# A Mamba-2 layer with a mixture-of-experts tail: the state projection behind the output projection, and VectorE's step laid out anew

## The chip, the core and the metric

The kernel runs on one core of one Trainium2 chip. The metric is the device time of one execution in microseconds (us), the median of several runs. TensorE (PE in the rows; PEld is its weight load), VectorE (DVE), ScalarE (ACT), GpSimd (POOL) and SyncE (SP, which issues the DMAs) run side by side, each through a list of its own, and wait for each other on semaphores.

## The reference, cut to what matters

The input is (2, 512, 512): two rows of 512 tokens. A layernorm is followed by a Mamba-2 layer with 128 heads of 64 channels, 8 groups, state size 128 and chunks of 128 tokens, then by a second layernorm and a small mixture of LoRA experts. The Mamba part, per head and chunk:

```
hs   = silu(conv4(x @ W_x) + bias);  X = hs * dt;  gate = x @ W_gate
Y_diag = ((C B^T) * L) @ X                       # inside a chunk
states = (B * decay)^T @ X                       # of each chunk
state[c] = chunk_decay * state[c-1] + states[c]  # carried over the chunks
Y_off  = (C @ state[c-1]) * exp(cumsum(A dt))    # from the chunks before
y = (Y_diag + Y_off + D * hs) * silu(gate)
out = rmsnorm_by_group(y) * norm_weight @ W_out
```

## The kernel before

The 8192 channels are cut into 64 tiles of 128 channels (two heads), for each of the two rows of tokens. The groups of eight tiles share one normalisation. B, C and their product are made first, for each row of tokens; then one loop of 67 steps runs over the tiles, and it holds most of the time. In one step every engine works on several tiles at different stages. A step has the tiles `tq, tp, ta, tx, tb, tc`, which are 4, 3, 2, 1, 0 and -1 tiles ahead of the step's own number; a stage whose tile doesn't exist is left out.

TensorE's list of an ordinary step, in the order of before:

- `project_input(tb)` (L916, into `bank_c` and `bank_b`): the chunk states; then `y_diag(tb)` (L927, into `bank_d`).
- `transposes` of `hs` for `tx` (L837, into `bank_c`).
- `project_state(tb)` (L936, into `bank_b`): three products of C with the carried state. It waits for VectorE's `carry`.
- `project_out(tc)` (L951 to L953, twelve matmuls into the four `acc` banks), and for the last tile of a group `squares(tc)` (L961, into `bank_d`).
- `project_gate(ta)` (L828, 12 matmuls into `bank_c`), which waits for ScalarE's `x_dt`; then `project_hs(tp)` (L828, 12 matmuls into `bank_a`).

The order of each engine's list is written out by hand in its `step` function. `done(eng, name, i)` makes an engine wait until tile `i` has passed a stage.

VectorE's list of before: `carry(tb, 1)`, `carry(tb, 2)` (L651, four instructions, read `bank_b`), `tap 1` (L610, a tap of the convolution, reads `bank_a`), the skip term (L690, reads `bank_d`), `tap 2`, the product with Y_off (L700, reads `bank_b`), `tap 3`, the sum (L706), the gating (L713), at a group's end `ms` (L719), `fall_off 0` (L668, a scan over 512 tokens for head 0), the low half of the gated tile `y_lo` (L725), `mix 0` (L673), `fall_off 1`, `mix 1`, and at a group's end `join_group` (L659, four instructions). `tap 1` waits for `first_tap` of ScalarE (L447), the first `carry` for ScalarE's copy of the first state (L467).

ScalarE's list: `first_tap` (L447), the state copy (L467), the high half of the output weights (L471), `x_dec` and `x_dt` by head (L455), `hs` (L488), `y_hi` (L492), the square (L500 or L498), `sg` (L504), and the high half of the next input weights (L441). GpSimd makes the low halves of the weights (L331, L352) and adds the squares (L345); at a group's end it makes `rms` (L358). SyncE loads weights and broadcast rows one or two tiles ahead.

In the changed part of TensorE's list before:

```
                        transposes(hs[:, tx.q, :], bank_c).then_inc(s["tr_pe"], 1)
                    if tb:
                        project_state(tb)
                    if tc:
...
                        project_out(tc)
```

Of the kernel before, what the change touches and what calls it, by code (L numbers as in the profile page):

```python
# [14 lines left out]
def preln_mamba2_moe_kernel(nc, x_d, wmain_d, wbc_d, wdt_d, par_d, bcpar_d, head_d, wo_d,  # L15
# [28 lines left out]
    with ExitStack() as ctx:  # L44
# [99 lines left out]
        def chunks(bank, lo=0, hi=NT):  # L144
            return bank[:, lo * P:hi * P].rearrange("p (c l) -> p c l", l=P)
# [44 lines left out]
        def done(eng, name, i, each=1, part=None):  # L190

            if i >= 0:
                eng.wait_ge(s[name], i * each + (part or each))
# [332 lines left out]
        def _(dve):  # L526
# [31 lines left out]
            for b in range(NB):  # L558
# [45 lines left out]
                def tap(ta, lag):  # L604
                    if lag == 1:
                        done(dve, "u0", ta.i)
                    else:
                        done(dve, "conv", ta.i, 3, lag - 1)
                    hp = par[:, ta.n, :]
                    v.scalar_tensor_tensor(out=u[:, lag:T], in0=bank_a[:, 0:T - lag],  # L610
                                           scalar=hp[:, TAP3 - lag:TAP3 - lag + 1], in1=u[:, lag:T],
                                           op0=ALU.mult, op1=ALU.add).then_inc(s["conv"], 1)
# [50 lines left out]
                def fall_off(ta, i):  # L663

                    if i == 0:
                        dve.wait_ge(s[f"fade_in{ta.q}"], (ta.pair + 1) * 32)
                    done(dve, "mdone", ta.i - 1, 2, i + 1)
                    v.tensor_tensor_scan(fall[:, i], fade_row[:, ta.q, i], ident4[:], 0.0, ALU.mult, ALU.add)\  # L668
                        .then_inc(s["fall_done"], 1)

                def mix(ta, i):
                    done(dve, "fall_done", ta.i, 2, i + 1)
                    v.tensor_tensor(m_t[:, ta.q, i], chunks(fall[:, i]), g_res[:, ta.g], ALU.mult)\  # L673
                        .then_inc(s["mdone"], 1)

                def step(tq, tp, ta, tx, tb, tc):
                    conv = ta and ta.n >= 1
                    if ta and ta.n == 0:

                        dve.wait_ge(s["bc_g_done"], b * NG + NG)  # L680
                        dve.wait_ge(s["dt_done"], b * 3 + 3)
                    if tb:
                        carry(tb, 1)
                        carry(tb, 2)
                    if conv:
                        tap(ta, 1)
                    if tb:
                        done(dve, "ydiag_pe", tb.i)
                        done(dve, "y_gated", tb.i - 1)
                        v.scalar_tensor_tensor(out=y1[:], in0=hs[:, tb.q, :],  # L690
                                               scalar=par[:, tb.n, SKIP:SKIP + 1], in1=bank_d[:],
                                               op0=ALU.mult, op1=ALU.add).then_inc(s["y_skip"], 1)
                    if conv:
                        tap(ta, 2)
                    if tb:

                        done(dve, "yoff_pe", tb.i)
                        done(dve, "y_sum", tb.i - 1)
                        dve.wait_ge(s[f"sdo_in{tb.q}"], (tb.pair + 1) * 32)
                        v.tensor_tensor(y2[:], bank_b[:, P:T], sdo[:, tb.q, :], ALU.mult).then_inc(s["y_off"], 1)  # L700
                    if conv:
                        tap(ta, 3)
                    if tb:
                        done(dve, "y_off", tb.i)
                        done(dve, "y_skip", tb.i)
                        v.tensor_tensor(y1[:, P:T], y1[:, P:T], y2[:], ALU.add).then_inc(s["y_sum"], 1)  # L706

                        done(dve, "y_sum", tb.i)
                        done(dve, "sgate", tb.i)
                        done(dve, "y_hi", tb.i - 1)  # L710
                        done(dve, "y_sq", tb.i - 1)
                        done(dve, "y_lo", tb.i - 1)
                        v.tensor_tensor(yg[:], y1[:], sg[:, tb.q, :], ALU.mult).then_inc(s["y_gated"], 1)  # L713
                    if tc and not tb:

                        layernorm(b + 1, (NB - 1) - b)
                    if tc and tc.g == NG - 1:
                        done(dve, "ssq_pe", tc.group)
                        v.tensor_scalar(ms[:], bank_d[:, 0:NT], 1.0 / (NG * P), EPS, ALU.mult, ALU.add)\  # L719
                            .then_inc(s["ms_done"], 1)  # L720
                    if ta:
                        fall_off(ta, 0)
                    if tb:
                        done(dve, "y_hi", tb.i)
                        v.scalar_tensor_tensor(out=y_split[:, tb.q, 1], in0=yg[:],  # L725
                                               scalar=par[:, tb.n, NORMW:NORMW + 1],
                                               in1=y_split[:, tb.q, 0].bitcast(F32),
                                               op0=ALU.mult, op1=ALU.subtract).then_inc(s["y_lo"], 1)
                    if ta:
                        mix(ta, 0)  # L730
                        fall_off(ta, 1)
                        mix(ta, 1)
                    if tc and tc.g == NG - 1:
                        done(dve, "rms_done", tc.group)
                        done(dve, "out_pe", tc.i)
                        done(dve, "group_done", tc.group - 1, NT)
                        join_group(range(NT))
# [82 lines left out]
        def _(pe):  # L820
# [14 lines left out]
            def transposes(src, dst):  # L835
                for k in range(4):
                    last = v.transpose(dst[:, k * P:(k + 1) * P], src[:, k * P:(k + 1) * P], ident)  # L837
                return last
# [3 lines left out]
            for b in range(NB):  # L842
# [89 lines left out]
                def project_state(tb):  # L932

                    done(pe, "state_done", tb.i, 2 * (NS - 1))
                    for c in range(1, NT):
                        last = v.matmul(bank_b[:, c * P:(c + 1) * P], state[:, c - 1, :],  # L936
                                        c_res[:, tb.g, c * P:(c + 1) * P], start=True, stop=True)
                    last.then_inc(s["yoff_pe"], 1)
# [17 lines left out]
                def squares(tc):  # L956

                    done(pe, "sq_acc", tc.i)
                    done(pe, "y_skip", min(tc.n + 1, NTILE - 1) + tc.i - tc.n)
                    for t in range(NT):  # L960
                        last = v.matmul(bank_d[:, t:t + 1], sqacc[:, t * P:(t + 1) * P], ones[:, 0:1],  # L961
                                        start=True, stop=True)
                    last.then_inc(s["ssq_pe"], 1)

                def step(tq, tp, ta, tx, tb, tc):
                    if tb:

                        if tx:
                            done(pe, "sgate", tx.i)
                        if tb.n == 0:  # L970
                            pe.wait_ge(s["bc_g_done"], b * NG + NG)
                        if tc and tc.g == 0 and tc.n:
                            done(pe, "ms_done", tc.group - 1)
                        project_input(tb)
                        y_diag(tb)
                    if tx:

                        if tx.n == 0:
                            pe.wait_ge(s["bc_b_done"], b * NG + NG)
                        done(pe, "silu", tx.i)  # L980
                        done(pe, "sgate", tx.i)
                        if tb:
                            done(pe, "state_first", tb.i)
                        transposes(hs[:, tx.q, :], bank_c).then_inc(s["tr_pe"], 1)
                    if tb:
                        project_state(tb)
                    if tc:

                        if tc.n == 0:

                            pe.wait_ge(s["bc_conv"], (b * NG + NG) * 6)
                        project_out(tc)
                        if tc.g == NG - 1:
                            squares(tc)
                    if ta and ta.n:

                        done(pe, "x_dt_done", tx.i)
                        project_gate(ta)
                    if tp:

                        done(pe, "conv", tp.i - 1, 3)
                        project_hs(tp)
# [112 lines left out]
```

## Time and profile before

| what | value |
|---|---|
| median of 3 runs | 1734.23 us (1733.46 to 1736.62) |
| profiled execution, its own time | 1737.32 us |
| profiled execution, span | 1735.4 us |
| mean granted TensorE clock | 0.988 of full speed |
| busy: TensorE, VectorE, ScalarE, GpSimd | 96%, 82%, 63%, 39% |
| weight loads of TensorE busy | 79% |

The span is the time from the first to the last instruction of the profiled execution. A matmul's end in the rows is modelled, since matmuls overlap; starts tell more than ends. In a row, `x6` means that six instructions of a kind are merged. A float32 product of 128 by 128 appears as two loads and two matmuls, so the three products of `project_state` are six. An entry in square brackets is idle time of the engine ahead of the instruction, with what ended it. L828 is the line of a helper that both input projections use, so their banks tell them apart.

### The profile page before, as it was taken

How to read it: one execution, taken by the hardware profiler on the slowest of the kernel's cores; microseconds unless marked ns; L12 is line 12 of the kernel's file. 1: busy time of each engine (PE TensorE's matmuls, PEld its weight loads, DVE VectorE, ACT ScalarE, POOL GpSimd, SP SyncE). 2: the span in 40 equal slices, each digit the busy share in tenths (PEclk: the TensorE clock that was granted, in tenths of full speed). 3: DMA queues.
4: the chain of work that ended last, by engine and by line, in shares of the span. 5: the costliest groups of instructions: out<-in, count | busy, mean ns of one | idle time of the engine just before them, and what ended most of it. 6: DMA issues, size and time to landing. Idle time of an engine off the chain costs nothing.

```text
span 1735.4 us, 29053 instructions
## 1 busy us (share of the span) xinstructions
PE 1671.2 (96%) x9720; PEld 1378.2 (79%) x9720; DVE 1416.7 (82%) x2400; ACT 1099.8 (63%) x2959; POOL 684.1 (39%) x424
## 2 busy tenths in 40 slices
PE   6889999999999999999788999999999999999977
PEld 5778888888888888888677888888888888888865
DVE  4788888888888888888767888888888888888885
ACT  4566666666666666666465666666666666666640
POOL 2324434443444344434322344344434443444330
PEclk9999999999999999999999999999999999999999
DMA  3244444544444444442124443454444434444311
GB/s 123 91 141 140 124 129 133 140 129 125 132 139 131 123 133 139 130 125 89 61 64 147 127 141 125 130 131 140 126 128 131 140 124 131 131 140 124 101 54 49
DMA packets 101507, 210.91 MB, mean 122 GB/s; under 512 B 13552, under 2 KB 30576, under 8 KB 101232
## 3 DMA queue, kind: packets, MB, share of 16 engines
q1 hardware_dynamic: 101360, 209.06, 40.0%
q8 instruction: 79, 1.29, 0.3%
q14 instruction: 68, 0.56, 0.1%
HBM read 205.87 MB, written 3.15 MB: 120 GB/s over the span
## 4 chain that ended last, share of the span: by engine, by line
PE 91%; DVE 5%; ACT 2%; issue 1%; DMA 0%; POOL 0%; POOLq 0%; DVEq 0%; ACTq 0%
PE bank_a L828 22%; PE bank_c L828 21%; PE bank_d L927 7%; PE acc L953 6%; PE acc L951 6%; PE acc L952 6%; PE bank_b L936 6%; PE bank_c L837 4%; PE bank_b L916 3%; PE acc L828 3%; PE bank_c L916 2%; PE bank_b L828 1%; PE acc L837 1%; PE bank_d L961 1%; DVE stats L537 1%
## 5 line engine op out<-in xcount | busy, mean ns | idle before, releaser
L331 POOL TENSOR_TENSOR wlo<-wraw,whi 128x1024 fp32r<-128x1024 f32 x128 | 304.5, 2379 | 824.6 <-PE bank_a L828 806.4
L668 DVE TENSOR_TENSOR_SCAN fall<-fade_row,ident 128x512 f32<-128x512 f32 x256 | 311.6, 1217 | 0.1
L651 DVE SCALAR_TENSOR_TENSOR state<-state,chunk_decay,bank_b 128x64 f32<-128x64 f32 x512 | 120.8, 277 | 216.4 <-ACT state L467 211.7
L610 DVE SCALAR_TENSOR_TENSOR u<-bank_a,par,u 128x511 f32<-128x511 f32 (+2 forms) x384 | 284.9, 742 | 0.3
L455 ACT ACTIVATE x_dec<-bank_c,decay 128x64 f32<-128x64 f32 x768 | 171.0, 322 | 95.7 <-PE bank_c L837 95.7
L455 ACT ACTIVATE x_dt<-bank_c,dt_tok 128x64 f32<-128x64 f32 x1024 | 227.8, 377 | 0.0
L828 PE MATMUL bank_a<-xhi,whi 128*128 128x512 f32 x544 | 219.9, 404 | 5.4 <-DVE y L624 5.4
L828 PE MATMUL bank_a<-xlo,whi 128*128 128x512 f32 x544 | 216.9, 399 | 0.0
L828 PE MATMUL bank_c<-xhi,whi 128*128 128x512 f32 x512 | 205.6, 402 | 11.3 <-ACT x_dt L455 11.3
L828 PE MATMUL bank_a<-xhi,wlo 128*128 128x512 f32 x544 | 216.2, 397 | 0.0
L951 PE MATMUL acc<-wo_split,y_split 128*128 128x512 f32 x512 | 211.6, 413 | 1.7 <-DVE y_split L725 1.7
L447 ACT ACTIVATE u<-bank_a,par 128x512 f32<-128x512 f32 x128 | 99.6, 778 | 169.4 <-PE bank_a L828 169.4
L828 PE MATMUL bank_c<-xhi,wlo 128*128 128x512 f32 x512 | 205.3, 401 | 0.0
L828 PE MATMUL bank_c<-xlo,whi 128*128 128x512 f32 x512 | 204.3, 399 | 0.0
L953 PE MATMUL acc<-wo_split,y_split 128*128 128x512 f32 x512 | 201.3, 393 | 0.0
L952 PE MATMUL acc<-wo_split,y_split 128*128 128x512 f32 x512 | 200.1, 391 | 0.0
L673 DVE TENSOR_TENSOR m_t<-fall,g_res 128x512 f32<-128x512 f32 x256 | 186.3, 728 | 4.5
L352 POOL TENSOR_TENSOR wo_split<-woraw,wo_split 128x512 fp32r<-128x512 f32 x128 | 166.2, 1299 | 10.5 <-ACT wo_split L471 10.5
L504 ACT ACTIVATE sg<-bank_c 128x512 f32<-128x512 f32 x128 | 76.5, 598 | 144.1 <-PE bank_c L828 144.1
L345 POOL TENSOR_TENSOR sqacc<-sqacc,sq 128x512 f32<-128x512 f32 x112 | 145.8, 1302 | 32.4 <-ACT sq L500 32.4
L927 PE MATMUL bank_d<-m_t,x_dt 128*64 128x128 f32 x2048 | 140.1, 279 | 0.0
L492 ACT ACTIVATE y_split<-yg,par 128x512 fp32r<-128x512 f32 x128 | 92.7, 724 | 71.8 <-DVE yg L713 71.8
(238 smaller groups left out, 3219.0 us busy)
## 6 DMA issues: line engine op xcount, KB each, us to landing
wraw<-in_wmain_dram SPq DMA_DIRECT2D x128, 512.0 KB, 3.9
fade_row<-fade_scratch SPq DMA_DIRECT2D x256, 256.0 KB, 4.4
woraw<-in_wo_dram SPq DMA_DIRECT2D x128, 256.0 KB, 2.9
sdo<-exp_acs_scratch SPq DMA_DIRECT2D x256, 96.0 KB, 4.1
wraw<-in_wbc_dram SPq DMA_DIRECT2D x16, 512.0 KB, 3.5
xacc<-in_x_dram SPq DMA_DIRECT2D x2, 1024.0 KB, 6.4
out_dram<-xacc SPq DMA_DIRECT2D x8, 256.0 KB, 2.0
c_res<-in_wbase_dram SPq DMA_DIRECT2D x1, 1024.0 KB, 5.5
```

Of the source, the lines that this page charges most:

```text
L331: v.tensor_tensor(wlo[:, tp.q].rearrange("p a k c -> p (a k c)"), wraw[:, tp.q, :], whi[:, tp.q].rearrange("p a k c -> p (a k c)").bitcast ...
L345: v.tensor_tensor(sqacc[:], sqacc[:], sq[:], ALU.add).then_inc(s["sq_acc"], 1)
L352: v.tensor_tensor(wo_split[:, tb.q, 1], woraw[:, tb.q, :], wo_split[:, tb.q, 0].bitcast(F32), ALU.subtract).then_inc(s["wo_lo"], 1)
L455: last = v.activation(out[:, c, ch], bank_c[:, c * P + i * HD:c * P + (i + 1) * HD], ACT.Copy, scale=head_column(table, tile, c, i))
L610: v.scalar_tensor_tensor(out=u[:, lag:T], in0=bank_a[:, 0:T - lag], scalar=hp[:, TAP3 - lag:TAP3 - lag + 1], in1=u[:, lag:T], op0=ALU.mult ...
L668: v.tensor_tensor_scan(fall[:, i], fade_row[:, ta.q, i], ident4[:], 0.0, ALU.mult, ALU.add)\
L673: v.tensor_tensor(m_t[:, ta.q, i], chunks(fall[:, i]), g_res[:, ta.g], ALU.mult)\
L828: last = v.matmul(out, a(k), c(k), start=start and k == 0 and j == 0, stop=stop and k == KC - 1 and j == 2)
L927: last = v.matmul(bank_d[i * HD:(i + 1) * HD, c * P:(c + 1) * P], x_dt[:, c, i * HD:(i + 1) * HD], m_t[:, tb.q, i, c, :], start=True, stop ...
L951: v.matmul(acc[t][:], yhi[:, tok], wohi, start=tc.g == 0, stop=False)
L952: v.matmul(acc[t][:], yhi[:, tok], wolo, start=False, stop=False)
L953: last = v.matmul(acc[t][:], ylo[:, tok], wohi, start=False, stop=tc.g == NG - 1)
```

## The change

On TensorE, `project_state(tb)` goes behind `project_out(tc)` and `squares(tc)` in every step that has a tile `ta`; in the last steps of a row, which have none, it stays ahead. On VectorE the list becomes: `tap 1`, `carry 1`, `carry 2`, `tap 2`, skip term, `tap 3`, `fall_off 0`, product with Y_off, sum, gating, (`ms`), `mix 0`, `fall_off 1`, `y_lo`, `mix 1`, (`join_group`). No instruction is added or taken away.

```diff
+                    if conv:
+                        tap(ta, 1)
                     if tb:
                         carry(tb, 1)
                         carry(tb, 2)
                     if conv:
-                        tap(ta, 1)
+                        tap(ta, 2)
                     if tb:
...
                                                op0=ALU.mult, op1=ALU.add).then_inc(s["y_skip"], 1)
                     if conv:
-                        tap(ta, 2)
+                        tap(ta, 3)
+                    if ta:
+                        fall_off(ta, 0)
                     if tb:
...
                         v.tensor_tensor(y2[:], bank_b[:, P:T], sdo[:, tb.q, :], ALU.mult).then_inc(s["y_off"], 1)
-                    if conv:
-                        tap(ta, 3)
-                    if tb:
                         done(dve, "y_off", tb.i)
...
                     if ta:
-                        fall_off(ta, 0)
+                        mix(ta, 0)
+                        fall_off(ta, 1)
                     if tb:
                         done(dve, "y_hi", tb.i)
...
                     if ta:
-                        mix(ta, 0)
-                        fall_off(ta, 1)
                         mix(ta, 1)
...
-                    if tb:
+                    if tb and not ta:
+
                         project_state(tb)
                     if tc:
...
                         if tc.g == NG - 1:
                             squares(tc)
+                    if tb and ta:
+                        project_state(tb)
```

## Rows read from the trace of the kernel before

**Rows 1.** The page: share of the last chain by engine

```profile
PE 91%; DVE 5%; ACT 2%; issue 1%; DMA 0%; POOL 0%; POOLq 0%; DVEq 0%; ACTq 0%
```

**Rows 2.** Waits, whole run: us in total, times, longest us

```profile
PEld bank_c L837 <- issue: 21.6, 126, 0.2
...
PEld bank_c L828 <- ACT x_dt L455: 12.2, 4, 3.6
...
PEld bank_b L936 <- DVE state L651: 8.8, 20, 1.9
```

**Rows 3.** Last chain, 600 to 630 us: start, us, what

```profile
606.24 0.45 PE bank_b L916 x4
...
608.29 0.77 PE bank_b L936 x6
...
611.83 2.81 PE bank_c L828 x12
```

**Rows 4.** One ordinary step: its us, busy us of PE, PEld, DVE, ACT, POOL; PE's clock

```profile
606.11:617.54 11.43, 11.43 (x71) 9.46 (x70) 9.41 (x16) 7.82 (x22) 4.86 (x4) 1.00 0.47 133
```

**Rows 5.** A line's matmuls: duration ns min/median/max, first and last start

```profile
L905 PE MATMUL bank_d<-c_res,hs x64: 275/275/275, 42.7 to 922.0; 128*128 128x128 f32 x64
```

**Rows 6.** Waits of TensorE's loads, 125 to 815 and 956 to 1648 us

```profile
PEld bank_b L936 <- DVE state L651: 1.8, 7, 0.3
...
PEld bank_b L936 <- DVE state L651: 2.5, 9, 0.3
```

**Rows 7.** Timeline, VectorE, one ordinary step: start, us, instruction

```profile
607.09 0.98 DVE L651 SCALAR_TENSOR_TENSOR state<-state,chunk_decay,bank_b 128x64 f32<-128x64 f32 x4 [1.92 <-ACT state L467]
607.99 0.75 DVE L610 SCALAR_TENSOR_TENSOR u<-bank_a,par,u 128x511 f32<-128x511 f32 x1
608.65 0.74 DVE L690 SCALAR_TENSOR_TENSOR y<-hs,par,bank_d 128x512 f32<-128x512 f32 x1
...
611.09 0.55 DVE L706 TENSOR_TENSOR y<-y 128x384 f32<-128x384 f32 x1
611.67 0.69 DVE L713 TENSOR_TENSOR yg<-y,sg 128x512 f32<-128x512 f32 x1
612.28 1.22 DVE L668 TENSOR_TENSOR_SCAN fall<-fade_row,ident 128x512 f32<-128x512 f32 x1
613.42 0.72 DVE L725 SCALAR_TENSOR_TENSOR y_split<-yg,par,y_split 128x512 fp32r<-128x512 f32 x1
...
614.66 1.22 DVE L668 TENSOR_TENSOR_SCAN fall<-fade_row,ident 128x512 f32<-128x512 f32 x1
615.91 0.69 DVE L673 TENSOR_TENSOR m_t<-fall,g_res 128x512 f32<-128x512 f32 x1
```

**Rows 8.** Timeline, ScalarE and GpSimd, the same step

```profile
606.10 2.37 POOL L331 TENSOR_TENSOR wlo<-wraw,whi 128x1024 fp32r<-128x1024 f32 x1 [6.57 <-PE bank_a L828]
606.11 0.78 ACT L447 ACTIVATE u<-bank_a,par 128x512 f32<-128x512 f32 x1 [1.32 <-PE bank_a L828]
...
609.52 1.78 ACT L455 ACTIVATE x_dt<-bank_c,dt_tok 128x64 f32<-128x64 f32 x8
609.67 1.30 POOL L352 TENSOR_TENSOR wo_split<-woraw,wo_split 128x512 fp32r<-128x512 f32 x1
...
614.67 0.60 ACT L504 ACTIVATE sg<-bank_c 128x512 f32<-128x512 f32 x1 [1.03 <-PE bank_c L828]
```

**Rows 9.** Timeline, TensorE and VectorE, at a group's end

```profile
576.30 0.95 PE L961 MATMUL bank_d<-ones,sqacc 128*128 128x1 f32 x8
...
581.61 2.72 DVE L659 SCALAR_TENSOR_TENSOR xacc<-acc,rms,xacc 128x512 f32<-128x512 f32 x4
```

**Rows 10.** Timeline, GpSimd and VectorE, in the first steps of a row of tokens

```profile
98.42 3.10 POOL L331 TENSOR_TENSOR wlo<-wraw,whi 128x1024 fp32r<-128x1024 f32 x1 [8.45 <-PE bank_a L828]
99.42 2.65 DVE L673 TENSOR_TENSOR m_t<-fall,g_res 128x512 f32<-128x512 f32 x1
```

**Rows 11.** Timeline, TensorE, in the last steps of the first row of tokens

```profile
827.46 0.94 PE L936 MATMUL bank_b<-c_res,state 128*128 128x128 f32 x6 [1.65 <-DVE state L651]
```

## The prediction

> **What bounds the kernel now.** I read the page's chain first: TensorE holds 91% of the chain that ended last [rows 1]. One ordinary step, cut out by the windows view, shows why: 11.43 us long, TensorE busy for all of it at the full clock of 2.4 GHz, VectorE for 9.41, ScalarE for 7.82 [rows 4]. So a step lasts as long as TensorE's list, and an edit pays only if that list loses time. The table of waits comes next. VectorE's `carry` waits 1.92 us a step for ScalarE's state copy [rows 7], but that engine has time to spare. Of TensorE's own waits two touch the change: its loads wait for VectorE's `carry` ahead of `project_state`, 8.8 us in 20 times [rows 2], and for the input gate's `x_dt`, 12.2 us in 4 times, which is the start of the rows of tokens [rows 2].
>
> The table of waits hides the larger part, since it leaves out short idle times. The chain in order of time shows it. Four instructions of L916 take 0.45 us, 0.112 each; six of the same size in L936 take 0.77, where six times 0.112 is 0.67 [rows 3]. The missing 0.10 us is in the first of them: the last `carry` ends at 607.09 + 0.98 = 608.07 [rows 7], so the load of L936 can't be hidden behind the transposes ahead of it. The transposes themselves end on the chain at 608.29 and L936 follows at once [rows 3], but its first matmul has its weights to wait for. That products behind transposes need not pay this is seen in L905, which also follows transposes, behind waits long met: all 64 of its matmuls take 275 ns, with no long first one [rows 5].
>
> **TensorE's part of the change.** In the same units:
>
> 1. The transposes are followed by `project_out`, whose inputs (`wo_lo`, `y_lo`) are of the step before. If its first load hides as L905's does, it starts on the chain at 608.29. It takes 611.83 - 609.06 = 2.77 [rows 3], so ends at 611.06.
> 2. `project_state` comes next, six at 0.112, 0.67, to 611.73. Its load hides behind a 0.23 us matmul. `carry` must be done by then; below it ends at 608.6, 2.4 us early.
> 3. `project_gate` starts at 611.73 in place of 611.83. It also waits for `x_dt`, done at 609.52 + 1.78 = 611.30 [rows 8], unchanged, as ScalarE starts it off the transposes. Its first load leads the matmul by at most one matmul, 2.77 / 12 = 0.23, so 0.2 us of cover are left.
>
> So 0.10 us a step. Of the 64 steps of a row with a `tb`, the first has no `tc`, so nothing moves past anything (its later `carry` lies under the up to 3.6 us for which the gate waits for `x_dt` [rows 2]); the last two have no `ta`; and the gain of the one before them is swallowed by VectorE's pace (below). That leaves 60 steps a row, 120 in all, and 120 x 0.10 = 12 us. The bounds: 0.10 is all that is there; if the first load of L951 stays exposed as L936's is, it is 0. I take the whole, by L905.
>
> In the step behind a group's end, four instructions of `join_group`, 2.72 us [rows 9], push `carry` back. The waits in the two stretches of steady steps are 16, together 4.3 us [rows 6]; a part of each, between 0 and the exposed 0.10, is already counted; I take 0.07 (an estimate, since a short idle time of a load is partly hidden), so 4.3 - 16 x 0.07 = 3.2 us more, bounds 2.7 and 4.3. Sum of TensorE: 15.2 us.
>
> **VectorE's part.** I lay the new list out from differences of starts [rows 7]: `carry` 0.90, a tap or the skip 0.66, a scan 1.14, the Y_off product 0.58 (it is now waited for at once, as the like-sized sum is), sum 0.58, gating 0.61, `y_lo` and the first `mix` together 1.24, the last 0.69. `tap 1` may start when `first_tap` ends, 606.11 + 0.78 = 606.89 [rows 8], so at 606.92. Then `carry` 607.58 (done 608.6), `tap 2` 608.48, skip 609.14, `tap 3` 609.80, scan 610.46, Y_off product 611.60. The last needs `project_state`, done near 611.73 + its tail; I take 611.75 to 612.0. The rest: sum 0.58 later, gating, `mix`, scan, `y_lo`, `mix`, to an end at 611.75 + 0.58 + 0.58 + 0.61 + 1.24 + 1.14 + 0.69 = 616.6. Before it was 615.91 + 0.69 = 616.6 too [rows 7]. The list keeps the length; the next `tap 1` comes at 618.2, so 1.6 us are left.
>
> One cost is new: the scan at 610.46 reads two tiles of SBUF, while GpSimd's L352 runs from 609.67 to 610.97 [rows 8]. Before, the first VectorE instruction of that kind was the sum at 611.09 [rows 7], behind GpSimd's end. That such a pair holds each other up the trace shows at 99.42: a `mix` beside L331 took 2.65 us for 0.69 [rows 10]. So I expect the first scan to end some 0.5 us late and the list at 617.0, 1.2 us ahead of its next start. The Trainium skill has the rule (SBUF — State Buffer, "SBUF: two separate sides"): a VectorE instruction with two SBUF inputs and a GpSimd instruction that reads SBUF share a port pair as an exclusive lock, and the later one blocks fully. By that rule, as by the row, the scan pays and TensorE's sum stays, as long as the 1.2 us hold.
>
> ScalarE: the gating starts at 612.9 instead of 611.67, 1.2 us later, or 1.6 with the lock. Behind it stand `y_hi`, the square, `sg` and the next weights. The idle 1.03 us ahead of `sg` and 1.32 ahead of `first_tap` [rows 8] take this up; 0.7 us stay. GpSimd's and SyncE's lists keep their order; the transfers are issued one or two steps ahead, and the one that now frees later (behind `y_off`) frees a step before its use.
>
> **A group's end.** `squares` now stands ahead of `project_state` too; it needs the skip term, done at 609.9 on the ordinary scale, and starts near 611.1. Eight matmuls of 0.112 [rows 3, 9], 0.9 us, delay the Y_off product, so VectorE's list ends at 617.5 and `join_group` at 620.2. The next `tap 1` would be at 606.92 + 11.33 + 0.9 = 619.15, so it is 1.0 us late, and `carry` is done at 609.6 of its step, still 1.4 us before `project_state` asks at 611.06. The list catches up in that step with its 1.2 to 1.6 us of spare time. Cost 0; without this cover, 1.0 us in each of 14 steps.
>
> **The ends of the rows.** The last steps lack projections, so VectorE sets their pace: L936 waits 1.65 us there [rows 11]. The list has the same length, the saved 0.1 us of step 61 is swallowed, and the overlaps with GpSimd fall elsewhere. I take 0, bounds -1 and +1 us a row.
>
> **The sum.** Against its own time, the profiled execution goes from 1737.3 to 1737.3 - 15.2 = 1722.1 us. It was 3.1 us over the median of the runs, so the forecast is 1734.2 - 15.2 = 1719.0, say 1719 us, 0.9% faster.
>
> **The rivals.**
>
> - *The load stays exposed.* Something other than `carry` (the two waits of L951, the change from float32 to the split type) keeps L951's first load back to where L936's was. Against it: L905 behind transposes [rows 5]. Then only the 3.2 us of the steps behind a group's end stay: 1731 us, 0.18% faster, no measurable change. It is also what comes out if `x_dt` eats the gain at the gate, where 0.2 us of cover are left. Chance 0.09.
> - *TensorE's issue is late behind the transposes: slower.* Ahead of the transposes each step shows 21.6 / 126 = 0.17 us of idle with nothing waited for [rows 2]. If the waits ahead of L951 bring the same 0.17 behind the transposes, its load comes 0.17 - 0.07 = 0.10 later than that of L936 did. 106 ordinary steps lose 0.10, the other 14 (4.3 / 16 = 0.27 before) still gain 0.10: +9 us, 1743 us. It decides once L951's load comes later than L936's did. For it: the gap exists. Against: L905 has none. Chance 0.05.
> - *VectorE becomes the bound.* If the first scan were held for a whole L331, as the `mix` at 99.42 was, 2.4 us instead of 0.5, its list would take 9.7 + 2.4 = 12.1 us against 11.33: 0.7 us a step over the new step of TensorE, and 120 x 0.7 - 15.2 = +69 us, 1803. Against: L331 ends at 608.47 [rows 8], two microseconds before the scan. Chance 0.02.
> - *More comes back than the 0.10.* The twelve matmuls of `project_out` take 0.231 us each and the gate's 2.81 / 12 = 0.234 [rows 3], so the spacing depends on the place. If the gate's fell to 0.231, 0.04 us a step, 4 us, and the rows' ends gave their 1 us each: 1713 us. Chance 0.09; with the forecast's 0.75 on the same side.
>
> **How the numbers follow.** A measurement here tells about 0.2% (3.5 us) from no change. Faster by more than that, under 1730.8: forecast 0.75 and the last rival 0.09, 0.84. Within 0.2%: the exposed load, 0.09. Slower: 0.05 and 0.02, 0.07. The range from 1712 to 1731 us takes in both bounds of the 0.10 and of the rows' ends, and leaves out the slower rivals and some of the tails.
>
> **What the profile after would show.** L936's mean matmul falls to 275 ns, with no wait for `carry` left but in the two last steps of each row. An ordinary step is 11.33 us. `tap 1` is the first of VectorE's list, with some 1.2 us idle before it; the first scan beside L352 takes near 1.7 us instead of 1.22; the Y_off product waits shortly for L936. Wrong would be: a long first matmul of L951 that the text above calls hidden, idle of TensorE's loads ahead of the gate with `x_dt` as its releaser, or VectorE without idle time.

## The result and the profile after

| | before | after |
|---|---|---|
| median of 4 runs each | 1734.57 us (1733.46 to 1736.62) | 1719.53 us (1717.47 to 1721.18) |
| profiled execution, its own time and span | 1737.32, 1735.4 us | 1719.6, 1717.7 us |

The ratio after to before is 0.9911, with a 95% interval from 0.9894 to 0.9929: 0.9% faster. The forecast was 1719.0 us.

The page after, busy time of the engines and the shares of the last chain, to be read against [rows 1]:

```profile
PE 1653.5 (96%) x9720; PEld 1373.5 (80%) x9720; DVE 1454.4 (85%) x2400; ACT 1079.2 (63%) x2959; POOL 679.3 (40%) x424
...
PE 92%; DVE 5%; ACT 2%; issue 0%; DMA 0%; POOL 0%; POOLq 0%; DVEq 0%; ACTq 0%
```

One ordinary step after, by the windows view, with the columns of [rows 4]:

```profile
600.00:611.33 11.33, 11.33 (x73) 9.44 (x70) 9.80 (x17) 7.66 (x23) 4.90 (x4) 1.00 0.48 133
```

The last chain after, in order of time (start, us, what), answers to [rows 3]:

```profile
599.52 1.02 PE bank_d L927 x16
600.55 0.59 PE bank_c L837 x4
601.13 0.23 PE acc L951
...
603.66 0.23 PE acc L953
603.89 0.67 PE bank_b L936 x6
604.56 2.81 PE bank_c L828 x12
607.37 2.81 PE bank_a L828 x12
...
610.84 1.02 PE bank_d L927 x16
```

`project_state` takes 0.67 us, six times 0.112, where it took 0.77, and `project_out` follows the transposes with nothing lost. From one `y_diag` to the next are 610.84 - 599.52 = 11.32 us. I measured every step of both traces in this way. Ordinary steps were 11.40 to 11.43 us, but for three of the second row (11.48, 11.71 and 11.71), and are 11.32 or 11.33. Over steps 2 to 61 of both rows the traces differ by 7.7 and 8.3 us, 16.1 in all when added before rounding.

In the step behind a group's end the gain is larger. Two lines of the chain before, and their two after:

```profile
583.64 1.02 PE bank_d L927 x16
585.28 0.94 PE bank_b L936 x6
595.25 1.02 PE bank_d L927 x16
```

```profile
576.88 1.02 PE bank_d L927 x16
581.25 0.67 PE bank_b L936 x6
588.20 1.02 PE bank_d L927 x16
```

11.61 us became 11.32. Before, L936 stands on the chain with 0.94 us here, and with 0.67 after.

VectorE's timeline of the same step (start, us, instruction, idle time ahead of it), to be read against [rows 7]:

```profile
599.76 0.75 DVE L610 SCALAR_TENSOR_TENSOR u<-bank_a,par,u 128x511 f32<-128x511 f32 x1 [1.43 <-ACT u L447]
600.43 0.97 DVE L651 SCALAR_TENSOR_TENSOR state<-state,chunk_decay,bank_b 128x64 f32<-128x64 f32 x4
...
603.29 1.61 DVE L668 TENSOR_TENSOR_SCAN fall<-fade_row,ident 128x512 f32<-128x512 f32 x1
604.83 0.53 DVE L704 TENSOR_TENSOR y<-bank_b,sdo 128x384 f32<-128x384 f32 x1
...
605.98 0.69 DVE L714 TENSOR_TENSOR yg<-y,sg 128x512 f32<-128x512 f32 x1
...
607.19 1.22 DVE L668 TENSOR_TENSOR_SCAN fall<-fade_row,ident 128x512 f32<-128x512 f32 x1
...
608.97 0.69 DVE L673 TENSOR_TENSOR m_t<-fall,g_res 128x512 f32<-128x512 f32 x1
```

GpSimd and ScalarE around it, to be read against [rows 8]:

```profile
602.52 1.31 POOL L352 TENSOR_TENSOR wo_split<-woraw,wo_split 128x512 fp32r<-128x512 f32 x1
610.26 2.37 POOL L331 TENSOR_TENSOR wlo<-wraw,whi 128x1024 fp32r<-128x1024 f32 x1 [6.43 <-PE bank_a L828]
```

```profile
608.34 1.04 ACT L441 ACTIVATE whi<-wraw 128x1024 fp32r<-128x1024 f32 x1
610.27 0.78 ACT L447 ACTIVATE u<-bank_a,par 128x512 f32<-128x512 f32 x1 [0.89 <-PE bank_a L828]
```

`carry` no longer waits and is done by 601.4, 2.5 us before L936. The first scan is held up by L352 and takes 1.61 us; the second, with no GpSimd beside it, 1.22. The last `mix` starts 1.29 us ahead of L331, and 0.70 ahead in the 14 steps behind a group's end; it starts 2.99 us behind the gating. These distances turned out to matter more than anything else here.

### The profile page after: what moved, and what is told of

It reads as the page before. It is cut to its first block, busy times and chain, and to the rows that moved or that the text cites. A ratio compares the mean times of both kernels' runs of the same rounds, so it can differ in the third digit from the quotient of the medians.

```text
span 1717.7 us, 29053 instructions
## 1 busy us (share of the span) xinstructions
PE 1653.5 (96%) x9720; PEld 1373.5 (80%) x9720; DVE 1454.4 (85%) x2400; ACT 1079.2 (63%) x2959; POOL 679.3 (40%) x424
## 3 DMA queue, kind: packets, MB, share of 16 engines
q8 instruction: 79, 1.29, 0.3%
## 4 chain that ended last, share of the span: by engine, by line
PE 92%; DVE 5%; ACT 2%; issue 0%; DMA 0%; POOL 0%; POOLq 0%; DVEq 0%; ACTq 0%
PE bank_a L828 22%; PE bank_c L828 21%; PE bank_d L927 7%; PE acc L951 7%; PE acc L953 7%; PE acc L952 6%; PE bank_b L936 5%; PE bank_c L837 4%; PE bank_b L916 3%; PE acc L828 3%; PE bank_c L916 2%; PE bank_b L828 1%; PE acc L837 1%; PE bank_d L961 1%; DVE stats L537 1%; DVE u L624 0%
## 5 line engine op out<-in xcount | busy, mean ns | idle before, releaser
L331 POOL TENSOR_TENSOR wlo<-wraw,whi 128x1024 fp32r<-128x1024 f32 x128 | 305.5, 2387 | 790.3 <-PE bank_a L828 772.1
L668 DVE TENSOR_TENSOR_SCAN fall<-fade_row,ident 128x512 f32<-128x512 f32 x256 | 351.9, 1375 | 0.1
L828 PE MATMUL bank_c<-xhi,whi 128*128 128x512 f32 x512 | 216.1, 422 | 10.4 <-ACT x_dt L455 10.4
L951 PE MATMUL acc<-wo_split,y_split 128*128 128x512 f32 x512 | 212.1, 414 | 1.7 <-DVE y_split L727 1.7
L673 DVE TENSOR_TENSOR m_t<-fall,g_res 128x512 f32<-128x512 f32 x256 | 181.3, 708 | 0.3
L352 POOL TENSOR_TENSOR wo_split<-woraw,wo_split 128x512 fp32r<-128x512 f32 x128 | 166.2, 1298 | 5.5 <-ACT wo_split L471 5.5
L441 ACT ACTIVATE whi<-wraw 128x1024 fp32r<-128x1024 f32 x128 | 134.3, 1049 | 0.0
L828 PEld LDWEIGHTS bank_a<-xhi,whi 128*128 128x128 f32 x544 | 102.8, 189 | 31.2 <-issue 6.3
```

The source lines that it names most:

```text
L331: v.tensor_tensor(wlo[:, tp.q].rearrange("p a k c -> p (a k c)"), wraw[:, tp.q, :], whi[:, tp.q].rearrange("p a k c -> p (a k c)").bitcast ...
L352: v.tensor_tensor(wo_split[:, tb.q, 1], woraw[:, tb.q, :], wo_split[:, tb.q, 0].bitcast(F32), ALU.subtract).then_inc(s["wo_lo"], 1)
L828: last = v.matmul(out, a(k), c(k), start=start and k == 0 and j == 0, stop=stop and k == KC - 1 and j == 2)
L951: v.matmul(acc[t][:], yhi[:, tok], wohi, start=tc.g == 0, stop=False)
```

## The experiments

Each ratio is to the kernel before, run on the same chip in the same series, with its 95% interval. A step's length is again the distance between two `y_diag`.

**TensorE's part alone.** The new place of `project_state`, VectorE's list of before:

```diff
-                    if tb:
+                    if tb and not ta:
                         project_state(tb)
...
                             squares(tc)
+                    if tb and ta:
+                        project_state(tb)
```

> The kernel before with TensorE's new order alone; VectorE keeps its old list, in which the Y_off product stands ahead of the third tap and of both scans. Theory (VectorE's list has to fit): in an ordinary step the product waits until 611.75 on the scale of before instead of starting at 609.97, so the list ends 1.8 us later, at 618.4, just when the next carry is due (607.09 + 11.32 = 618.41); its last mix also meets GpSimd's L331, which starts at 617.4. Ordinary steps still gain 0.11 us each, since carry has to be done only 2.4 us later than before; but behind a group's end the carry comes 1.5 to 2.5 us too late in 14 steps. That gives 1740 to 1755 us. Rival (the move on TensorE is all that matters, the new list of VectorE does nothing): 1719 to 1722 us.

Measured: 1776.44 us, ratio 1.0237 (1.0221 to 1.0252), slower, and more so than expected. VectorE's and GpSimd's timelines in a steady stretch:

```profile
604.50 1.22 DVE L668 TENSOR_TENSOR_SCAN fall<-fade_row,ident 128x512 f32<-128x512 f32 x1
605.75 2.70 DVE L673 TENSOR_TENSOR m_t<-fall,g_res 128x512 f32<-128x512 f32 x1
```

```profile
605.04 2.86 POOL L331 TENSOR_TENSOR wlo<-wraw,whi 128x1024 fp32r<-128x1024 f32 x1 [9.52 <-ACT whi L441]
```

The last `mix` starts behind L331 and takes 2.70 us in place of 0.69. This meeting is there from the second step on, in all but 12 of the 128 steps. Up to the first group's end the steps are still 11.31 or 11.32 us. A group's end then takes 13.4 to 13.7 us and the step behind it 13.2, with 11.41 to 11.45 us in the steps after that; but four of the 14 groups' ends take 14.9 to 15.3, and behind those the steps are 11.32 again. In the steps of 11.4 us VectorE has no idle time left, so its list, 2.0 us longer by the meeting, sets their length.

**VectorE's part alone.** The new list, `project_state` in its old place.

```diff
-                    if tb and not ta:
-
+                    if tb:
                         project_state(tb)
...
                             squares(tc)
-                    if tb and ta:
-                        project_state(tb)
```

(against the changed kernel)

> VectorE's new list alone; TensorE keeps the old order, with the state projection ahead of the output projection. Theory: the first tap ahead of carry makes carry end 0.48 us later than in the kernel before, and L936 waits for it with nothing between: 106 ordinary steps x 0.48 + 14 steps behind a group's end x 0.66 = 60 us, about 1795 us. Rival (the gain comes from VectorE's list, as its dependent pairs stand apart): faster than before, 1720 to 1730 us.

Measured: 1790.69 us, ratio 1.0316 (1.0299 to 1.0333). L936 now waits for `carry` in every step, as this row of the waits (us in total, times, longest) says:

```profile
PEld bank_b L936 <- DVE state L651: 71.4, 128, 0.8
```

Ordinary steps are 11.89 to 11.94 us, but for two of 12.2. So neither half is any good without the other.

**ScalarE's state copy ahead of `first_tap`, in the kernel before.** The smallest edit that makes `carry` early: the wait and the copy move up.

```diff
                 def step(tq, tp, ta, tx, tb, tc):
+                    if tb:
+
+                        done(act, "state_pe", tb.i, 2, 1)
+                        v.activation(state[:, 0, :], bank_c[:, 0:P], ACT.Copy).then_inc(s["state_first"], 1)
                     if ta and ta.n >= 1:
...
                         first_tap(ta)
                     if tb:
-
-                        done(act, "state_pe", tb.i, 2, 1)
-                        v.activation(state[:, 0, :], bank_c[:, 0:P], ACT.Copy).then_inc(s["state_first"], 1)
```

> The kernel before with one edit on ScalarE: the copy of the first state stands ahead of the first tap of the convolution, so carry can start at about 606.7 instead of 607.09 and ends at 607.7, before L936's load is due at 608.02. Nothing moves on TensorE or VectorE. Theory (the 0.11 us of a step is only carry coming too late to hide L936's load): an ordinary step falls to 11.32 us as after the change; the 14 steps behind a group's end gain nothing, since join_group sets carry there: 106 x 0.113 = 12 us, 1722 to 1723 us. Rival (the place of L936 among the other matmuls makes the gain, behind long matmuls or with another change of types): 1733 to 1735 us, no change.

Measured: 1721.83 us, ratio 0.9922 (0.9907 to 0.9937). Ordinary steps are 11.31 to 11.35 us (one is 11.48); steps behind a group's end stay at 11.59 to 11.62. On the chain of an ordinary step `project_state`, here L937, takes 0.67 us in its old place:

```profile
567.42 0.67 PE bank_b L937 x6
```

This shows the mechanism: the 0.1 us came from `carry` ending too late for the load of L936, and an edit that makes `carry` timely without moving `project_state` gets them too. What the change has beyond it are the steps behind the groups' ends. The steps show this; the ratios of the two totals, 0.9922 and 0.9911, lie within each other's intervals.

**The same copy moved in the changed kernel.**

> The changed kernel with ScalarE's state copy put ahead of first_tap, which alone brought the kernel before to 1721.8 us. If both edits remove the same 0.1 us a step (the exposed load of L936), they don't add: carry is long in time, ordinary step stays 11.32 us, 1718 to 1722 us. Rival (they remove different idle time): 1706 to 1710 us.

Measured: 1718.92 us, ratio 0.9909 (0.9895 to 0.9924), steps 11.32: the gains are the same gain, and don't add.

**Carry ahead of `tap 1` in the changed kernel.**

```diff
-                    if conv:
-                        tap(ta, 1)
                     if tb:
                         carry(tb, 1)
                         carry(tb, 2)
                     if conv:
+                        tap(ta, 1)
                         tap(ta, 2)
```

> The changed kernel with carry put back ahead of tap 1 on VectorE. carry then waits for ScalarE's state copy, 0.28 us behind first_tap, so VectorE's list starts some 0.2 us later, out of 1.43 us of spare time. Theory (only the place of project_state, not of carry, makes the gain): ordinary step 11.32 us, 1718 to 1721 us. Rival (tap 1 ahead of carry is needed): behind a group's end, where the list is 1.0 us late, hs comes later than ScalarE's spare time allows, those 14 steps grow by 0.2 to 1 us: 1723 to 1735 us.

Measured: 1720.16 us, ratio 0.9915 (0.9898 to 0.9931). Every step of the middle is as in the changed kernel. This piece of the new layout makes no difference to the time.

**One and three instructions more in VectorE's list.** The changed kernel with the skip term computed 1 or 3 times more, into a tile that nobody reads:

```diff
+                        for r in range(n):
+                            v.scalar_tensor_tensor(out=spare_t[:, r, :], in0=hs[:, tb.q, :],
+                                                   scalar=par[:, tb.n, SKIP:SKIP + 1], in1=bank_d[:],
+                                                   op0=ALU.mult, op1=ALU.add)
                         v.scalar_tensor_tensor(out=y1[:], in0=hs[:, tb.q, :],
```

> The changed kernel with one more instruction on VectorE in each step: the skip term (L692, 0.66 us from start to start) is made once more into a spare tile ahead of the real one. Theory (VectorE has 1.43 us idle a step and the first scan loses 0.39 us to GpSimd's L352 because both read SBUF): the scan now starts behind L352's end and takes 1.22 us again, so the list grows by 0.66 - 0.39 = 0.27 us only; ScalarE has 0.89 us to spare ahead of first_tap (0.30 behind a group's end), so the time stays at 1719 to 1721 us. Rival (the scan is slow in this place for another reason): scans stay at 1.61 us and the list grows by 0.66; the time still stays unless VectorE or ScalarE had no room, then up to 1719 + 120 x 0.66 = 1798 us.

> The changed kernel with three more such instructions on VectorE in each step, 1.98 us, 1.59 after the scan's 0.39 is given back. Theory (the next bound is the loop from the gating over y_hi, the square, sg and the next weights on ScalarE to first_tap and back to VectorE's first tap): with the durations of the changed kernel this loop takes 12.0 us against 11.32, so 0.7 us a step, about 1805 us, and VectorE keeps some idle time for ScalarE's first_tap. Rival 1 (VectorE's own list is the bound, 9.42 + 1.98 = 11.40 us): 1745 to 1760 us. Rival 2 (there is room for it all): 1719 us.

Measured: one more, 1722.43 us, ratio 0.9922 (0.9906 to 0.9939), 1.4 us over its range, with steps of 11.32 us as in the changed kernel; the last full step of a row grows from 9.70 to 10.16 us. The first scan of an ordinary step starts behind L352's end and is short again, by GpSimd's and VectorE's timelines:

```profile
602.65 1.30 POOL L353 TENSOR_TENSOR wo_split<-woraw,wo_split 128x512 fp32r<-128x512 f32 x1
```

```profile
604.08 1.22 DVE L669 TENSOR_TENSOR_SCAN fall<-fade_row,ident 128x512 f32<-128x512 f32 x1
```

So the scan's 0.39 us are a matter of place: 0.66 us of work more cost VectorE's list only 0.26, as its idle time ahead of `tap 1` goes from 1.43 to 1.17 us.

Three more: 1831.43 us, ratio 1.0546 (1.0531 to 1.0562), more than the 1805 expected; ordinary steps 11.90 us. ScalarE's timeline shows a ring that is closed with nothing left in it:

```profile
580.45 0.73 ACT L493 ACTIVATE y_split<-yg,par 128x512 fp32r<-128x512 f32 x1 [2.21 <-DVE yg L719]
581.08 0.62 ACT L501 ACTIVATE sq<-yg 128x512 f32<-128x512 f32 x1
581.60 0.58 ACT L505 ACTIVATE sg<-bank_c 128x512 f32<-128x512 f32 x1
582.08 1.05 ACT L442 ACTIVATE whi<-wraw 128x1024 fp32r<-128x1024 f32 x1
583.02 0.77 ACT L448 ACTIVATE u<-bank_a,par 128x512 f32<-128x512 f32 x1
```

The ring is the gating, `y_hi`, square, `sg`, the next `whi`, `first_tap`, and with it VectorE's next `tap 1`, from which VectorE's list leads to the next gating. `tap 1` still waits for `first_tap`:

```profile
583.83 0.75 DVE L611 SCALAR_TENSOR_TENSOR u<-bank_a,par,u 128x511 f32<-128x511 f32 x1 [0.43 <-ACT u L448]
```

VectorE is not the bound by its sum; the ring through both engines is. In the changed kernel the same ring has the 0.89 us ahead of `first_tap`. Three more instructions bring the gating later by 3 x 0.66 - 0.39 = 1.6 us; less 0.89 that is 0.7 a step, and 0.58 were measured. Most of the rest of the loss is at the groups' ends, 13.82 to 15.40 us in place of 12.21, and in the step behind them, up to 12.47; why is left open.

**`y_diag` ahead of `project_input`.** An attempt at a better kernel, from the changed one, to hide the start of the products with 64 columns of weights behind a long matmul:

```diff
-                        project_input(tb)
                         y_diag(tb)
+                        project_input(tb)
```

with the wait for `x_dt` moved along.

> The changed kernel with y_diag (L927) ahead of project_input (L916) on TensorE, so that the change of the array's tiling from 128 to 64 columns stands behind the long matmuls of the input projection instead of behind short ones. In the changed kernel L927 starts 0.09 us late behind L916 and pays 0.05 more in its first pair; L837 behind L927 pays 0.09 and 0.06 in the same way. Theory (the cost at the entry hides behind a long matmul): 0.10 to 0.14 us a step less, 12 to 17 us, 1703 to 1708 us. Against it stands that L916 is now 1.0 us later and ScalarE's copy of the first state with it, so the transposes may wait for the copy by 0.1 to 0.2 us: then 1715 to 1730 us. Rival (entry and exit cost the same wherever they stand): 1719 us or slower by that wait.

Measured: 1747.0 us, ratio 1.0065 (1.005 to 1.008): missed, slower than before. The loads' timeline:

```profile
607.74 0.85 PEld L927 LDWEIGHTS bank_d<-m_t,x_dt 128*64 128x64 f32 x16 [0.36 <-issue]
608.76 0.30 PEld L915 LDWEIGHTS bank_c<-x_dec,b_res 128*128 128x128 f32 x2 [0.17 <-issue]
609.68 0.42 PEld L837 LDWEIGHTS bank_c<-ident,hs 128*128 128x128 f32 x4 [0.17 <-issue]
```

Ordinary steps are 11.56 to 11.58 us, 0.24 to 0.26 over the changed kernel's. The load of `y_diag` is idle for 0.36 us where the weights change from 128 to 64 columns. Its first matmul starts 607.74 - 607.42 = 0.32 us behind the last one of 512 columns, which stand 0.23 apart, so it is 0.09 late. The expectation had counted the same 0.09 behind L916 in the changed kernel: the long matmul hides nothing, but nothing more is lost there either. The loss is behind `y_diag`, by TensorE's timeline:

```profile
608.76 0.49 PE L915 MATMUL bank_c<-x_dec,b_res 128*128 128x128 f32 x2
609.71 0.63 PE L837 MATMUL bank_c<-ident,hs 128*128 128x128 f32 x4
```

From L915 to L837 are 0.95 us, where six matmuls of 0.112 make 0.67. In this stretch lie the way back from 64 to 128 columns and a late start of L837, whose load is idle for 0.17 us though no change of width is ahead of it now. That load starts 0.11 us behind the end of ScalarE's copy of the first state, for which the transposes wait and which comes later here, as the expectation had feared. Whether the copy or something else makes that idle time, the run does not tell.

**What the new layout of VectorE's list is for.** From "TensorE's part alone" (1776 us) three more kernels go toward the change. First `tap 3` alone ahead of the product with Y_off:

```diff
+                    if conv:
+                        tap(ta, 3)
                     if tb:
                         done(dve, "yoff_pe", tb.i)
...
-                    if conv:
-                        tap(ta, 3)
```

> TensorE's new order with VectorE's old list in which one thing alone is moved: tap 3 stands ahead of the product with Y_off in place of behind it. The TensorE order with the old list took 1776.4 us. Theory (tap 3 behind the late product, and so ScalarE's hs, closes the loop): VectorE waits 1.1 us ahead of the product, hs comes when it did, mix 1 starts just ahead of GpSimd's L331 instead of behind it, ordinary step 11.32 us, total 1719 to 1725 us. Rival (the lock of mix 1 with L331 is the cause, tap 3 only a part of it): the list still ends some 1.2 us later than before, mix 1 meets L331, takes near 2.7 us, and the step stays at 11.40 us or over with 13 us steps at group ends: 1745 to 1776 us.

Measured: 1760.28 us, ratio 1.0144 (1.0125 to 1.0163), inside the rival's range: the first theory has fallen. In the first group, and in every second one after it, nothing meets and the steps are 11.32 us. In the others the last `mix` meets L331: from the third step behind the group's end on the steps are 11.49 and then 11.68 us, and the next group's end takes 15.48, behind which the meeting is gone again.

Then the first scan as well:

```diff
+                    if ta:
+                        fall_off(ta, 0)
                     if tb:
                         done(dve, "yoff_pe", tb.i)
...
                     if ta:
-                        fall_off(ta, 0)
-                    if tb:
```

> As the kernel with tap 3 alone moved, and the first scan moved ahead of the product with Y_off as well (carry still ahead of tap 1, mix 0 still behind y_lo). The scan fills the wait for project_state, so the list ends as early as in the changed kernel, far from GpSimd's L331. Expected by every theory: ordinary step 11.32 us, total 1718 to 1722 us. If it is over 1725 us, the order of tap 1 and carry, or of mix 0 and y_lo, is needed too.

Measured: 1881.23 us, ratio 1.0845 (1.0828 to 1.0862). I was wrong by 160 us: a step nearer to the change, and by far the worst kernel. Its steady steps are 12.56 us. VectorE's and GpSimd's timelines of one:

```profile
607.04 0.69 DVE L714 TENSOR_TENSOR yg<-y,sg 128x512 f32<-128x512 f32 x1
608.53 0.75 DVE L724 SCALAR_TENSOR_TENSOR y_split<-yg,par,y_split 128x512 fp32r<-128x512 f32 x1 [0.79 <-ACT y_split L492]
...
611.05 2.70 DVE L673 TENSOR_TENSOR m_t<-fall,g_res 128x512 f32<-128x512 f32 x1
```

```profile
610.58 2.63 POOL L331 TENSOR_TENSOR wlo<-wraw,whi 128x1024 fp32r<-128x1024 f32 x1 [6.99 <-ACT whi L441]
```

L331 waits for the projection that frees its tile and for `whi`, and `whi` follows the gating over `y_hi`, square and `sg`. So once ScalarE runs from `y_hi` to `whi` without a pause, L331 starts 610.58 - 607.04 = 3.54 us behind the gating, however late the gating is. The distance is 3.53 or 3.54 us in 92 steps of this kernel, in 75 with TensorE's part alone and in 48 with `tap 3` moved. So the last `mix` can't outrun the meeting by being late, it travels along. VectorE stands idle in such a step only in the wait of `y_lo`, so its list sets the 12.56 us. Here the last `mix` starts 4.01 us behind the gating, since `y_lo` waits 0.79 for `y_hi`; with `tap 3` alone moved it is 4.24, as the scan stands there too. In the changed kernel it is 608.97 - 605.98 = 2.99: the first scan stands ahead of the gating, and `mix 0` and the second scan fill the wait for `y_hi`. That is less than 3.54, so there the last `mix` comes first even when the ring is closed. The kernel with three more instructions shows it: in 104 of its steps L331 starts 3.53 or 3.54 us behind the gating and 0.55 behind the start of the last `mix`, which takes its ordinary 0.69. The kernel with `carry` first (1720 us) differs from this one by `y_lo` behind `mix 0` and the second scan, and by `tap 2` ahead of the skip term, and is 161 us faster.

If this is the cause, a short L331 must cure both. In these two, L331 computes 128 of its 1024 columns from a row's third tile on, so the low halves of the input weights are stale and the output is not the reference's:

```diff
+                    w = 128 if tp.n >= 2 else 1024
-                    v.tensor_tensor(wlo[:, tp.q].rearrange("p a k c -> p (a k c)"), wraw[:, tp.q, :],
+                    v.tensor_tensor(wlo[:, tp.q].rearrange("p a k c -> p (a k c)")[:, 0:w], wraw[:, tp.q, 0:w],
```

> The kernel with tap 3 and the first scan moved (TensorE's new order, carry first, y_lo still ahead of mix 0 and the second scan) took 1881 us; in its trace mix 1 starts behind GpSimd's L331 and takes 2.70 us in place of 0.69, and y_lo waits 0.79 us for y_hi. Here L331 computes 128 of its 1024 columns from the third tile of a row on, so the low halves of the input weights are stale and the output is not the reference's; all else is the same. Theory (the lock of mix 1 with L331 makes the 1881): with 2.0 us taken off VectorE's list a step returns to 11.32 us, 1718 to 1725 us. Rival (the wait of y_lo for y_hi, or the later product, makes it): steps of over 11.8 us stay, 1790 us or more.

> TensorE's new order with VectorE's old list, which took 1776 us, with L331 cut to 128 of its 1024 columns from the third tile of a row on (stale low halves of the input weights, output not the reference's). There tap 3 stands behind the product with Y_off, so ScalarE's hs waits up to 4.9 us for it, and mix 1 takes 2.70 us beside L331. Theory (the lock makes the loss): 1718 to 1730 us. Rival (the way from project_state over the product, tap 3 and hs to ScalarE's next first_tap is long enough by itself): ordinary steps of 11.4 us and over stay, 1745 to 1776 us.

Measured: 1728.36 us, ratio 0.9962 (0.9947 to 0.9977), and 1729.15 us, ratio 0.9963 (0.995 to 0.9975). 153 and 47 us have gone with one instruction cut short on an engine that was idle 60% and 56% of the time, and ordinary steps are 11.32 us in both. The first is 3 us over its expected range, the second within it. In the first one's trace `y_lo` still waits and the meeting is harmless (VectorE's and GpSimd's timelines):

```profile
606.74 0.75 DVE L725 SCALAR_TENSOR_TENSOR y_split<-yg,par,y_split 128x512 fp32r<-128x512 f32 x1 [0.79 <-ACT y_split L493]
...
609.26 0.69 DVE L674 TENSOR_TENSOR m_t<-fall,g_res 128x512 f32<-128x512 f32 x1
```

```profile
609.50 0.78 POOL L332 TENSOR_TENSOR wlo<-wraw,whi 128x128 fp32r<-128x128 f32 x1 [7.70 <-PE bank_a L828]
```

In the second the last `mix` still starts during L332 in 120 steps, but waits 0.07 us instead of 2:

```profile
610.62 0.76 DVE L674 TENSOR_TENSOR m_t<-fall,g_res 128x512 f32<-128x512 f32 x1
```

```profile
610.33 0.51 POOL L332 TENSOR_TENSOR wlo<-wraw,whi 128x128 fp32r<-128x128 f32 x1 [7.87 <-PE bank_a L829]
```

What stays between these and the changed kernel lies at the edges: with the scan moved, 0.25 us in each of 14 steps behind a group's end (3.5 us) and 3.0 in the last two steps of a row, twice; with the old list, 4.6 us in the last two steps of a row, twice.

## Why the prediction was right, and where it was off

- **TensorE is the bound and loses 0.10 us a step.** Right. Its source is as predicted: L936 0.77 to 0.67, L951 not exposed in its place, no wait of the gate for `x_dt` in ordinary steps. The size is 0.11 (0.08 in those that were 11.40 before), and 0.08 to 0.12 at the groups' ends. The kernel with the copy moved shows the same cause from the other side.
- **3.2 us more behind the groups' ends.** The 16 waits of [rows 6] are 14 in the steps behind groups' ends and two in the stray steps of 11.71 us, which the prediction did not tell apart. The 14 steps fell by 0.27 to 0.30 us, 4.1 in all, of which 14 x 0.11 = 1.5 is the ordinary part: 2.6, just under the lower bound given. The two stray steps gave 0.6 more than ordinary ones do, so that both together come near the 3.2. Both terms of the sum together, 15.2 predicted, came to 16.1 in the middle of the rows.
- **VectorE's list keeps its length, 1.2 us to spare.** It has 1.43 us of idle time ahead of `tap 1`. Two terms were off and offset each other in part: the lock costs 0.39 us, not 0.5, and the product with Y_off doesn't wait in ordinary steps, since the held-up scan ends (604.90) behind `project_state`. It waits 0.58 us at groups' ends alone. The Trainium skill (SBUF — State Buffer, "SBUF: two separate sides") says that of two such instructions the later blocks until the other is done, and the trace agrees to within 0.15 us: L352 ends at 603.83 and the scan 1.07 us later, where a scan that meets nobody takes 1.22.
- **ScalarE keeps 0.7 us.** 0.89 in ordinary steps, 0.30 behind a group's end.
- **`join_group` puts `tap 1` 1.0 us late, and it costs nothing.** Right, as the rows below show: `tap 1` follows `join_group` at once at 578.12, though `first_tap` had ended at 577.09, and the next `tap 1` waits again.

```profile
576.31 0.78 ACT L447 ACTIVATE u<-bank_a,par 128x512 f32<-128x512 f32 x1 [1.09 <-PE bank_a L828]
```

```profile
575.48 2.72 DVE L659 SCALAR_TENSOR_TENSOR xacc<-acc,rms,xacc 128x512 f32<-128x512 f32 x4
578.12 0.74 DVE L610 SCALAR_TENSOR_TENSOR u<-bank_a,par,u 128x511 f32<-128x511 f32 x1
...
588.45 0.75 DVE L610 SCALAR_TENSOR_TENSOR u<-bank_a,par,u 128x511 f32<-128x511 f32 x1 [0.84 <-ACT u L447]
```

- **The rows' ends, 0 with bounds of 1 us.** The last full step rose from 9.58 to 9.70 us and the next fell by 0.07. The profiled span fell by 17.7 us and the medians by 15.0; the 1.6 us by which the span exceeds the steps' 16.1 lie outside them, most at the rows' starts, which vary from one trace to the next whatever the kernel (a first step of 12.78 us in the changed kernel and 11.23 in the one with `carry` first). So that the median came within 0.5 us of the forecast is in part luck: its interval reaches from 1716 to 1722 us.
- **What the sum did not see.** The rival in which VectorE becomes the bound was priced at 1803 us by a meeting of a VectorE instruction with L331, with the first scan as the one that meets it and the distance from L331's end as the argument against. The kernel's real exposure was at the other end of the list, the last `mix` against the next L331, 1.29 us ahead of it and 0.70 behind a group's end. The forecast held because the list keeps that distance, which it had never computed: luck in this respect. That the meeting is real, comes back step after step, and costs 47 and 153 us is what the variants show; the way in which it costs is the one that the rival named, a list of VectorE too long for the step.

## What to carry to other kernels

Measure for a list not only whether it ends before its next start, but what the other engines run beside each of its two-input instructions, and tie those times to what releases them: if the other engine's instruction is released by this same list, being late doesn't avoid the meeting, and what counts is the order behind the releaser (2.99 us against 3.54 here). Moving one instruction of a set at a time can be far worse than all or none (1776, 1760, 1881, then 1720 us), so an intermediate step that loses does not condemn the target. A short matmul group that loads behind a late semaphore shows no wait row; compare its length on the chain with its count times the length of one.

## What the runs showed of the hardware

- A `mix` (0.69 us) that starts during L331 takes 2.65 to 2.90 us. Of the 256, that is 116 with TensorE's part alone, 50 with `tap 3` moved, 110 with the first scan too, and 2 each in the kernels before and after. In all of these it ends 0.54 to 0.56 us behind L331's end, and so it does where L331 is cut short and the `mix` takes 0.76.
- The other way round little is lost: with three more instructions L331 starts in 104 steps 0.54 or 0.55 us behind the start of the last `mix` and takes 2.38 to 2.40 us for 2.37.
- At the change from weights of 128 to 64 columns behind a matmul of 512 columns TensorE's loads are idle for 0.36 us with nothing waited for, and for 0.17 us at the way back.
- What follows `squares`, eight matmuls of one column, takes 0.11 us longer, whatever it is: the gate's twelve took 2.92 us there before, and after it is L936 that takes 0.78, the gate 2.81.
